# Fused attention and expert kernel: one of two softmax scalings moved from GpSimd to ScalarE, and three row additions moved behind the last activation

**Profiler page.** How to read it: one execution, slowest core, us unless ns; L and a number is a source line. 1 busy time by engine, 2 the same in 40 slices (tenths; PEclk the granted TensorE clock), 3 DMA queues, 4 the chain that set the end, 5 groups by cost and what they waited for, 6 DMA issues and landing times.

```text
span 532.6 us, 10614 instructions
## 1 busy us (share of the span) xinstructions
PE 470.1 (88%) x3463; PEld 366.0 (69%) x3463; DVE 360.6 (68%) x715; ACT 236.8 (44%) x508; POOL 260.0 (49%) x261
## 2 busy tenths in 40 slices
PE   0689998999978878999999996899989999999984
PEld 0456666667655667888788864787877878776862
DVE  5667767776767656778877794766346666666377
ACT  0455665566633354344534431421236676763110
POOL 3454555654653443330233210533758888885650
PEclk9799999999999999999999998659989999999997
DMA  6930000001990002000000018032575888877572
GB/s 189 355 138 2 1 1 0 0 1 21 363 401 7 1 0 81 1 1 0 0 0 0 31 49 313 4 131 80 204 243 165 271 280 267 275 253 244 164 227 99
DMA packets 29920, 64.80 MB, mean 122 GB/s; under 512 B 4672, under 2 KB 5184, under 8 KB 29504
## 3 DMA queue, kind: packets, MB, share of 16 engines
q1 hardware_dynamic: 21824, 47.77, 25.8%
q0 software_dynamic: 2560, 8.39, 4.8%
q10 hardware_dynamic: 5504, 8.23, 4.3%
HBM read 41.58 MB, written 22.81 MB: 121 GB/s over the span
## 4 chain that ended last, share of the span: by engine, by line
PE 57%; issue 14%; POOL 11%; DVE 10%; ACT 4%; DMA 1%; POOLq 1%; DVEq 0%; SPq 0%; ACTq 0%
PE banks L1269 9%; PE banks L1271 7%; PE banks L1270 7%; PE banks L1423 5%; PE banks L1637 5%; POOL GU L486 4%; PE banks L1480 3%; POOL GU L484 3%; POOL xs L553 3%; PE banks L1466 3%; PE banks L1603 2%; PE banks L1531 2%; PE banks L1319 2%; PE banks L1307 2%; DMA X<-in_x 1%
## 5 line engine op out<-in xcount | busy, mean ns | idle before, releaser
L562 POOL TENSOR_TENSOR Wl<-GU,Wh 128x1024 fp32r<-128x1024 f32 x31 | 73.5, 2371 | 0.1
L484 POOL TENSOR_TENSOR GU<-GU,rsums 128x512 f32<-128x512 f32 x32 | 34.8, 1088 | 57.3 <-DVE rsums L894 57.3
L612 ACT ACTIVATE GU<-banks,neg_max 128x512 f32<-128x512 f32 x64 | 43.4, 684 | 41.2 <-DVE neg_max L889 41.2
L1269 PE MATMUL banks<-Wh,SXh 128*128 128x256 f32 (+1 forms) x156 | 52.2, 334 | 8.2 <-DVE SXl L1150 6.1
L523 POOL TENSOR_TENSOR XNTh<-KTh,block_mask 128x512 fp32r<-128x512 f32 x16 | 16.7, 1043 | 80.8 <-DVE KTl L982 80.8
L889 DVE TENSOR_REDUCE neg_max<-banks 128x1 f32<-128x512 f32 x64 | 41.0, 684 | 13.9 <-PE banks L1307 13.9
L1319 PE MATMUL banks<-ident,GU 128*128 128x128 f32 x256 | 39.4, 286 | 11.2 <-POOL GU L484 6.0
L1271 PE MATMUL banks<-Wh,SXl 128*128 128x256 f32 (+1 forms) x156 | 48.7, 312 | 0.0
L1270 PE MATMUL banks<-Wl,SXh 128*128 128x256 f32 (+1 forms) x156 | 48.7, 312 | 0.0
L1319 PEld LDWEIGHTS banks<-ident,GU 128*128 128x128 f32 x256 | 28.0, 143 | 23.3 <-POOL GU L486 9.5
L700 ACT ACTIVATE GU<-banks 128x512 f32<-128x512 f32 x32 | 19.1, 597 | 55.1 <-PE banks L1466 55.1
(11 more groups left out here) (213 smaller groups left out, 1203.3 us busy)
## 6 DMA issues: line engine op xcount, KB each, us to landing
xs<-zeros SPq DMA_DIRECT2D x8, 1024.0 KB, 13.8
GU<-in_w_all SPq DMA_DIRECT2D x16, 512.0 KB, 5.3
CTX<-xs SPq DMA_DIRECT2D x31, 256.0 KB, 2.9
ys<-CTX ACTq DMA_DIRECT2D x31, 256.0 KB, 2.1
lora_in<-in_w_all SPq DMA_DIRECT2D x9, 256.0 KB, 2.6
X<-in_x SPq DMA_DIRECT2D x4, 512.0 KB, 6.3
CTX<-in_ctx_t SPq DMA_DIRECT2D x1, 2048.0 KB, 8.8
lora_out<-in_w_all SPq DMA_DIRECT2D x8, 256.0 KB, 2.7
```

Source lines behind the costliest of these rows:

```text
L484: gp.tensor_tensor(p_rows(n, 0), p_rows(n, 0), rsums[:, 2 * n:2 * n + 1].broadcast_to([P, D]), op=ALU.mult).then_inc(a_norm, 1)
L562: gp.tensor_tensor(Wl[:, v, 0:W_GU], w_gu, Wh[:, v, 0:W_GU].bitcast(F32), op=ALU.subtract).then_inc(r_wlg, 1)
L612: act.activation(p_rows(n, b), bank(s_bank), ACT.Exp, bias=neg_max[:, s_bank:s_bank + 1], accum_out=sums[:, 2 * n + b:2 * n + b + 1]).then ...
L1269: pe.matmul(out, lhs_h, rhs_h, start=first, stop=False)
```

**Old kernel.**

| what | value |
|---|---|
| median of three runs | 535.5 us (533.29 to 535.81) |
| the profiled execution | 534.31 us, span 532.6 us |
| TensorE matmul busy, whole span | 470.1 us (88%) |
| VectorE busy | 360.6 us (68%) |
| ScalarE busy | 236.8 us (44%) |
| GpSimd busy | 260.0 us (49%) |
| GpSimd L484 and L486, 32 each | 34.8 and 33.4 us |
| TensorE idle before L1319 transposes | 11.2 us, 6.0 of it ended by GpSimd L484 |
| the same pair of L889 maxima in two successive pairs | from 60.37 and from 76.69 us, 16.32 us apart |

**Reference program.**

```python
# x, ctx: (16, 64, 512)
def first_attention(x, init, Wq, bq, Wk, bk, Wv, bv):          # x is layer-normed
    q = einsum('dc,bct->btd', Wq, init) + bq
    k = einsum('dc,bct->bdt', Wk, init) + bk[None, :, None]
    attention = softmax(einsum('btd,bds->bts', q, k), axis=-1) # 512 x 512 per batch
    v = einsum('oc,bct->bto', Wv, x) + bv
    return einsum('bts,bsc->bct', attention, v)
x = x + first_attention(layernorm(x), ctx, ...)
x = x + lora_ffn(layernorm(x), ...)            # 8 softmax-weighted low-rank experts
x = x + second_attention(layernorm(x), ctx, ctx, ..., mask)
h = layernorm(x)                               # 16 experts, top 2, and a shared expert
x = x + (sum over the two chosen experts of weight * down(silu(g) * u)) + shared(h)
```

**Patch.** In the first attention, the scaling of the second batch's probabilities is taken from GpSimd and done by ScalarE as a Copy activation with a per-partition scale, between its copy of step n and its exponentials of step n+2. It has a semaphore of its own, and TensorE waits for it ahead of the second batch's transposes. GpSimd keeps the first batch. In the last stage, VectorE adds the returned rows of tiles 0 and 1, instead of 0 to 4, ahead of the last activation of the shared expert, and those of the rest behind it.

```diff
             # GpSimd
                 gp.wait_ge(a_rs, count(base, p, STEPS, n + 1))
                 gp.tensor_tensor(p_rows(n, 0), p_rows(n, 0), rsums[:, 2 * n:2 * n + 1].broadcast_to([P, D]),
                                  op=ALU.mult).then_inc(a_norm, 1)
-                gp.tensor_tensor(p_rows(n, 1), p_rows(n, 1), rsums[:, 2 * n + 1:2 * n + 2].broadcast_to([P, D]),
-                                 op=ALU.mult).then_inc(a_norm, 1)
             # ScalarE
+            def normalise_a(base, p, n):
+                act.wait_ge(a_rs, count(base, p, STEPS, n + 1))
+                act.activation(p_rows(n, 1), p_rows(n, 1), ACT.Copy, scale=rsums[:, 2 * n + 1:2 * n + 2]).then_inc(a_normA, 1)
+
             def pair(base, p):
                 for n in range(STEPS):
                     evacuate(base, p, n)
+                    if n + 1 < STEPS:
+                        normalise_a(base, p, n + 1)
+                    elif p + 1 < PAIRS:
+                        normalise_a(base, p + 1, 0)
                     if n + 2 < STEPS:
                         exponentials(base, p, n + 2)
...
             exponentials(None, 0, 0)
             exponentials(None, 0, 1)
+            normalise_a(None, 0, 0)
             values(None, 0)
             # VectorE, last stage
             act_low(1, 2)
-            for t in range(5):
+            for t in range(2):
                 add_routed(t)
             activated(1, 3)
             act_low(1, 3)
-            for t in range(5, PAIRS):
+            for t in range(2, PAIRS):
                 add_routed(t)
             for t in range(HALF_TILES, PAIRS):
                 add_shared(1, t)
             # TensorE, transposes
                 for b in range(2):
-                    pe.wait_ge(a_norm, count(base, p, 2 * STEPS, 2 * n + b + 1))
+                    pe.wait_ge((a_norm, a_normA)[b], count(base, p, STEPS, n + 1))
```

More of the change, by code:

```diff
@@ L234, in build @@
             "zeroed", "consts", "constants_set", "rows_seen", "moments", "rstd_step")]
-        (a_xn, a_qps, a_kps, a_vps, a_qh, a_kh, a_q, a_k, a_v, a_score, a_max, a_exp, a_tr, a_ptD, a_ptA, a_pv, a_rs, a_norm,
+        (a_xn, a_qps, a_kps, a_vps, a_qh, a_kh, a_q, a_k, a_v, a_score, a_max, a_exp, a_tr, a_ptD, a_ptA, a_pv, a_rs, a_norm, a_normA,
          a_x) = [sem("a_" + n) for n in (
              "xn", "qps", "kps", "vps", "qh", "kh", "q", "k", "v", "score", "max", "exp", "tr", "ptD", "ptA", "pv", "rs",
-             "norm", "x")]
+             "norm", "normA", "x")]
         (b_xn, b_tr, b_xnt, b_low, b_lg, b_mx, b_exp, b_lw, b_lwt, b_lwT, b_rec, b_y, b_x) = [sem("b_" + n) for n in (
```

**Effect.** Faster: a run takes 0.62% less time than it did.

The changed kernel takes 532.35 us (median of 16 runs, 528.44 to 534.26) against 535.44 us (16 runs, 533.09 to 537.48) on the same chips: ratio 0.9938, interval 0.9921 to 0.9954, so 3.1 us or 0.6% faster. The execution that was profiled is the slowest of the 16 of the changed kernel, 534.26 us with a span of 532.5 us, and the profile of before is one of the faster of its kernel, 534.31 us with 532.6 us. The two spans are therefore alike, and the gain has to be read stage by stage.

A forecast was written before the change was run, and what follows sets the result against it. Each first-attention pair was taken as bound by two stretches, VectorE with ScalarE, then TensorE almost without a gap. The terms summed as 535.5 - 4.0 - 0.5 + 0.7 = 531.7 us, range 529.0 to 535.2.

The forecast's parts named there:

- The wait for the second batch at step 3's transposes: First attention, head of TensorE's full stretch: GpSimd's second scaling lengthens the turn by 0.57 us, won seven times, 4.0 us.
- The same wait in other steps: First attention, steps other than 3: the second-batch wait should be swallowed by the VectorE and ScalarE stretch, gaining nothing.
- The wait for the first batch: First attention, ahead of TensorE's transposes: this wait stays, as GpSimd still scales the first batch.
- ScalarE's pass, 0.63 us, just fits: First attention, four passes a pair: about 0.63 us each, just fitting the tightest step; charged 0.1 us a pair, 0.7 in all.
- The first and last pair: Ends of the first attention, with less work between: may give half a microsecond more.
- The tail: Last stage: TensorE's last product starts some 4 us earlier, but VectorE's order holds the same work, so no gain.
- The way to slower: First attention: ScalarE awaits reciprocals, delaying two exponentials a pair by 0.63 us, 8.8 us over seven pairs; 539.8 us, chance 0.08.

**Why the prediction was right.**

The main cause: in each pair, the transposes of step 3, the last of its four steps of 128 query rows, stand at the head of the stretch that TensorE fills almost without a gap, and their second half waited for GpSimd, which scaled the two batches one behind the other. Scaled by ScalarE side by side with GpSimd's, both batches are ready. The distance from that turn to the scores behind it fell from 1.58 to 1.02 us, the repeat of a pair from 114.58 / 7 = 16.37 to 110.94 / 7 = 15.85 us, 3.64 us in the seven repeats from the first pair to the last. With ScalarE's pass in step 3 alone, the seven repeats take 110.84 us; with it in the other three steps alone, the five repeats that met no lapse of the clock take 16.33 to 16.48 us, as before (16.32 to 16.49). The whole times bear the gain out less evenly. With the attention half alone the kernel takes 531.76 us against 535.29, but with ScalarE in step 3 alone 532.99, so 2.3 us of the 3.8 that the trace leads one to expect, and the cause of that gap is open. With ScalarE in the other three steps alone it takes 537.54 us, ratio 1.0016 with an interval of 0.9991 to 1.0041.

- **The wait for the second batch at step 3's transposes lengthens them by 0.57 us a pair, and this is won seven times.** Right in place and size: they became 0.56 us shorter, and the repeats became 0.52 us shorter each.
- **The same wait in other steps is swallowed.** Right. With ScalarE in step 3 alone, step 2 still waited 0.24 us for GpSimd's second scaling, and yet the seven repeats were as short as with the whole change.
- **The wait for the first batch stays.** Right: 0.75 us before, 0.86 after.
- **ScalarE's pass, 0.63 us, just fits, at 0.1 us a pair.** The pass was sized from a copy without a per-partition scale and takes 0.72 us. The room was read a little too small: 64.65 us is where GpSimd's scaling starts, and the reciprocal itself ends at 64.57. The pass costs the tight step only 0.05 us (maxima to exponential 0.75 against 0.70 us), at most 0.35 us in seven pairs, where 0.7 was charged; the seven repeats with all four passes are 0.10 us longer than those with the pass in step 3 alone.
- **The first and last pair give half a microsecond more.** This is the step that failed, and in sign. The last pair became 0.59 us longer, 11.69 us against 11.10 from its step 2 maxima to the first copy of the next stage, because ScalarE has two weight copies of 1.5 us there and no idle time for the pass. With the last pair's scaling back on GpSimd it took 11.09 us. For the first pair the profiles give no size, since its start scatters with the clock, from 27.6 to 29.8 us.
- **The tail gives nothing.** Right: with the moved row additions alone the kernel took 535.34 us against 535.29. TensorE's last product started 4.4 us earlier, and VectorE took 17.90 us to its last additions where it had taken 17.91.
- **The way to slower**, ScalarE waiting for reciprocals and delaying two exponentials a pair by a whole pass, did not come about in the repeats: the reciprocal comes before the next maxima in VectorE's order, so ScalarE does not stand waiting for a reciprocal while maxima are ready. Only in the last pair, where ScalarE is busy with weights, does a pass push the exponentials back, by about 0.6 us.

The sum was 4.0 + 0.5 - 0.7 = 3.8 us, and the traces show 3.64 - 0.59 = 3.05 us, beside 3.09 us in the medians. That the forecast of 531.7 us lies only 0.7 us under the measured 532.35 is partly luck: the half microsecond won at the first and last pair was 0.59 us lost at the last, and the charge for ScalarE's passes, too large by some 0.35 us, covered part of that.

**What to carry to other kernels.**

Where engines take turns on the path, cut the repeat into the stretches that each of them sets, and count a removed wait only where it stands in the stretch of the engine that is full: the second batch's 0.34 us of idle time a pair, at the head of the full stretch, was worth 0.52 us a pair (it had also cut the turn in two), and three passes at other places brought no gain. Look apart at the first and last turn of a software pipeline, since the engine that has idle time in the middle may carry other work there, as ScalarE did with its weight copies. The wait of TensorE before its last product, 5.6 us long, was worth nothing here, as the engine that ends the kernel, VectorE, had the same work to do in either order.

**What the runs showed of the hardware.**

- The clock can lapse in stretches of the same code in one execution and not in another. The same stretch of the stage behind the first attention was granted 0.57 from 159 to 163 us in the profile of the full change, and 1.00 all through it (155 to 165 us) in that of its attention half alone. A lapse inside the first attention, with ScalarE's passes in steps 0 to 2 alone, cost 1.4 us (17.87 against 16.47 us a repeat), nearly half of the 3.1 us that the change is worth, so profiles of two kernels have to be compared stage by stage.
- At the start of the kernel after, the granted clock reads 1.00 from 18 to 24 us, and yet the matmuls there start 0.43 us apart, nearly twice the 0.23 us of those in the kernel before. Two rows from each, the same instructions, before and then after:

```profile
18.81 0.42 PE L1307 MATMUL banks<-XNTl,XNTh 64*128 64x512 f32 x2
19.04 0.43 PE L1307 MATMUL banks<-XNTh,XNTl 64*128 64x512 f32 x2
```

```profile
19.33 0.66 PE L1314 MATMUL banks<-XNTl,XNTh 64*128 64x512 f32 x2
19.75 0.66 PE L1314 MATMUL banks<-XNTh,XNTl 64*128 64x512 f32 x2
```

  That is the spacing of the same matmuls where the record does show the lower level: with ScalarE in step 3 alone they start at 28.67 and 29.09 us, in a stretch granted 0.50. The first matmuls of the kernel before are 0.43 us apart too (13.68 and 14.11 us), under a recorded 1.00. The recorded clock is not enough by itself; the spacing of like matmuls is to be read beside it.
- GpSimd and VectorE slow each other in certain pairs of operations. GpSimd's first scaling takes 1.04 us, but 1.26 in step 3 of each of the first seven pairs, before and after the change. At 69.13 us of the kernel after, for example, VectorE's tensor-scalar operation runs from 68.97 to 69.50. By the Trainium skill, page Perfetto Trace Analysis, section Optimizing Scalar/DVE Operations, the two engines share a read port of SBUF, and a VectorE operation that uses two ports holds it; the trace agrees, as the scaling that starts within such an operation takes 0.22 us longer. The other direction shows with ScalarE in step 3 alone: VectorE's subtraction at 74.44 us met GpSimd's second scaling (73.96 to 75.00) and took 1.10 us, and 1.02 to 1.10 us at its place in six pairs, instead of 0.68 in the kernel before; TensorE's next turn did not wait for it.
